# Masked graph attention with layernorm: the last row tile's transfers as 112 and 15 rows

### Which function is being tuned?

```python
q = x @ W_q.T + b_q
k = x @ W_k.T + b_k
v = x @ W_v.T + b_v
z = (q @ k.T) / sqrt(512) * adj
z = where(z == 0, -10000, z)
out = relu(softmax(z, axis=1) @ v)
return layernorm(x + out)
```

### What does the change do?

Each transfer of tile 25 (its rows of x in the first stage and again for the residual, of the adjacency, and of the output) is issued as two, of rows 0 to 111 and rows 112 to 126. The other tiles keep one transfer of 128 rows. The counts that consumers wait for are raised by 16 where there are two transfers.

```diff
+    EVEN_ROWS = LAST_ROWS // 16 * 16
...
+        def pieces(t):
+            if isinstance(t, int) and t == TILES - 1 and EVEN_ROWS < LAST_ROWS:
+                return [(0, EVEN_ROWS), (EVEN_ROWS, LAST_ROWS - EVEN_ROWS)]
+            return [(0, P)]
+
+        def landed(t, odd):
+            return 8 * (t - odd) + 16 * len(pieces(t))
+
+        ALL_X = [16 * sum(len(pieces(c)) for c in range(odd, TILES, 2)) for odd in range(2)]
...
-                sp.dma_start(x_in[odd][0:rows, :], x[bass.ds(t * P, rows), :]).then_inc(x_loaded[odd], 16)
+                for first, rows in pieces(t):
+                    sp.dma_start(x_in[odd][first:first + rows, :], x[bass.ds(t * P + first, rows), :]
+                                 ).then_inc(x_loaded[odd], 16)
...
-                sp.dma_start(adj_t[odd][0:rows, 0:N], adj[bass.ds(t * P, rows), :]).then_inc(adj_loaded[odd], 16)
+                for first, rows in pieces(t):
+                    sp.dma_start(adj_t[odd][first:first + rows, 0:N], adj[bass.ds(t * P + first, rows), :]
+                                 ).then_inc(adj_loaded[odd], 16)
...
-                sp.dma_start(out[bass.ds(t * P, rows), :], y[odd][0:rows, :]).then_inc(stored[odd], 16)
+                for first, rows in pieces(t):
+                    sp.dma_start(out[bass.ds(t * P + first, rows), :], y[odd][first:first + rows, :]
+                                 ).then_inc(stored[odd], 16)
...
-                sp.wait_ge(stored[odd], 16 * PAIRS)
+                sp.wait_ge(stored[odd], ALL_X[odd])
...
-                    act.wait_ge(adj_loaded[odd], 8 * (t - odd) + 16)
+                    act.wait_ge(adj_loaded[odd], landed(t, odd))
```

More of the change, by code:

```diff
@@ L202, in _, with load_x @@
         def _(sp):
-            def load_x(t, odd, rows, free_after):
+            def load_x(t, odd, free_after):
                 for semaphore, count in free_after:
                     wait(sp, semaphore, count)
-                sp.dma_start(x_in[odd][0:rows, :], x[bass.ds(t * P, rows), :]).then_inc(x_loaded[odd], 16)
-            def rows_of(t):
-                return LAST_ROWS if isinstance(t, int) and t == TILES - 1 else P
+                for first, rows in pieces(t):
+                    sp.dma_start(x_in[odd][first:first + rows, :], x[bass.ds(t * P + first, rows), :]
+                                 ).then_inc(x_loaded[odd], 16)
             def load_chunk(c, odd):
-                load_x(c, odd, rows_of(c), [(x_transposed, c - 1), (r_dot, c - 1)])
+                load_x(c, odd, [(x_transposed, c - 1), (r_dot, c - 1)])
             load_chunk(0, 0)
@@ L238, in load_adj @@
             def load_adj(t, odd):
-                rows = rows_of(t)
                 wait(sp, scores_taken, BLOCKS * (t - 1))
-                sp.dma_start(adj_t[odd][0:rows, 0:N], adj[bass.ds(t * P, rows), :]).then_inc(adj_loaded[odd], 16)
+                for first, rows in pieces(t):
+                    sp.dma_start(adj_t[odd][first:first + rows, 0:N], adj[bass.ds(t * P + first, rows), :]
+                                 ).then_inc(adj_loaded[odd], 16)
             def load_residual(t, odd):
@@ L248, in load_residual @@
                     free = [(x_transposed, TILES), (r_dot, TILES)]
-                load_x(t, odd, rows_of(t), free)
+                load_x(t, odd, free)
             def store(t, odd):
-                rows = rows_of(t)
                 wait(sp, y_ready, t + 1)
-                sp.dma_start(out[bass.ds(t * P, rows), :], y[odd][0:rows, :]).then_inc(stored[odd], 16)
+                for first, rows in pieces(t):
+                    sp.dma_start(out[bass.ds(t * P + first, rows), :], y[odd][first:first + rows, :]
+                                 ).then_inc(stored[odd], 16)
             def move_squares(t, odd, g):
@@ L464, in dot_r @@
                 wait(dve, r_ready, c - 1)
-                dve.wait_ge(x_loaded[odd], 8 * (c - odd) + 16)
+                dve.wait_ge(x_loaded[odd], landed(c, odd))
                 nc.vector.tensor_tensor_reduce(out=y[odd][:, :], in0=x_in[odd][:, :], in1=c_rows[:, :], scale=1.0,
@@ L582, in finish_tile @@
                 dve.wait_ge(out_taken, t + 1)
-                dve.wait_ge(x_loaded[odd], 16 * PAIRS + 8 * (t - odd) + 16)
+                dve.wait_ge(x_loaded[odd], ALL_X[odd] + landed(t, odd))
                 nc.vector.scalar_tensor_tensor(out=y[odd][:, :], in0=y[odd][:, :], scalar=0.0, in1=x_in[odd][:, :],
@@ L647, in transpose_x @@
             def transpose_x(c, odd):
-                pe.wait_ge(x_loaded[odd], 8 * (c - odd) + 16)
+                pe.wait_ge(x_loaded[odd], landed(c, odd))
                 wait(pe, xT_low, c - 1)
```

### What did one profiled run look like?

How to read it: one execution, slowest core, us unless ns; L and a number is a source line. 1 busy time by engine, 2 the same in 40 slices (tenths; PEclk the granted TensorE clock), 3 DMA queues, 4 the chain that set the end, 5 groups by cost and what they waited for, 6 DMA issues and landing times.

```text
span 1170.0 us, 16533 instructions
## 1 busy us (share of the span) xinstructions
PE 1062.7 (91%) x5348; PEld 623.1 (53%) x5348; DVE 868.0 (74%) x1522; ACT 442.0 (38%) x1026; POOL 15.5 (1%) x34
## 2 busy tenths in 40 slices
PE   7999979999999999999999999999999999306983
PEld 4555445655656556565565555655656556203551
DVE  4662788879789697896978969789788897008960
ACT  3441544533345243542445424454254542005330
POOL 0000000000000000000000000000000000000000
PEclk9999989999999999999999999999999999757996
DMA  5323231324233242333413334133332332002230
GB/s 173 88 81 109 93 106 35 118 81 122 62 112 115 81 123 58 112 103 97 123 52 116 99 103 121 51 112 100 110 91 77 103 107 62 26 27 66 56 82 12
DMA packets 97687, 104.25 MB, mean 89 GB/s; under 512 B 12804, under 2 KB 82692, under 8 KB 94337
## 3 DMA queue, kind: packets, MB, share of 16 engines
q1 hardware_dynamic: 97664, 103.96, 29.7%
HBM read 61.32 MB, written 6.81 MB: 58 GB/s over the span
## 4 chain that ended last, share of the span: by engine, by line
issue 98%; POOL 0%; POOLq 0%; DVE 0%
POOL rstd L311 0%; POOLq L309 0%; POOLq L311 0%; DVE y L592 0%; POOL identity L303 0%; POOL identity L307 0%; POOLq L307 0%; POOL eps L305 0%; POOL minus_half L304 0%; POOLq L795 0%
## 5 line engine op out<-in xcount | busy, mean ns | idle before, releaser
L643 PE MATMUL bank<-xT,G 128*128 128x512 f16 (+1 forms) x728 | 266.7, 366 | 75.1 <-DVE probs L520 69.1
L644 PE MATMUL bank<-xT,G 128*128 128x512 f16 (+1 forms) x728 | 266.6, 366 | 0.0
L645 PE MATMUL bank<-xT,G 128*128 128x512 f16 (+1 forms) x728 | 266.6, 366 | 0.0
L643 PE MATMUL bank<-V,pT 128*128 128x512 f16 x676 | 258.3, 382 | 7.5 <-DMA pT<-probs 7.5
L644 PE MATMUL bank<-V,pT 128*128 128x512 f16 x676 | 258.0, 382 | 0.0
L645 PE MATMUL bank<-V,pT 128*128 128x512 f16 x676 | 257.8, 381 | 0.0
L390 ACT ACTIVATE probs<-probs,exp_bias 128x512 f32<-128x512 f32 (+1 forms) x182 | 123.5, 679 | 336.4 <-DVE total L570 318.7
L520 DVE SCALAR_TENSOR_TENSOR probs<-bank,r_all,adj_t 128x512 f32<-128x512 f32 (+1 forms) x182 | 128.8, 708 | 75.1 <-PE bank L645 72.2
L543 DVE TENSOR_TENSOR pairs<-probs,pairs 128x512 f16<-128x512 f32 x156 | 105.5, 729 | 92.5 <-ACT pairs L317 92.4
L317 ACT ACTIVATE adj_t<-adj_t 128x512 f32<-128x512 f32 (+1 forms) x182 | 100.2, 582 | 171.6 <-DMA adj_t<-in_adj_dram 171.6
L551 DVE STREAM_TRANSPOSE probs<-pairs 128x512 uint32<-128x512 uint32 x156 | 161.0, 1112 | 0.0
(11 more groups left out here) (70 smaller groups left out, 778.6 us busy)
## 6 DMA issues: line engine op xcount, KB each, us to landing
adj_t<-in_adj_dram SPq DMA_DIRECT2D x25, 1663.5 KB, 6.8
pT<-probs SPq DMA_DIRECT2D x312, 64.0 KB, 2.0
pT<-probs SPq DMA_DIRECT2D x312, 48.0 KB, 1.9
x_in<-in_x_dram SPq DMA_DIRECT2D x50, 256.0 KB, 2.6
out_dram<-y SPq DMA_DIRECT2D x25, 256.0 KB, 2.1
adj_t<-in_adj_dram SPq DMA_DIRECT2D x1, 1650.5 KB
probs<-in_L_gnn_W_q_dram SPq DMA_DIRECT2D x4, 256.0 KB, 4.1
adj_t<-in_L_gnn_W_v_dram SPq DMA_DIRECT2D x4, 256.0 KB, 5.1
```

Of the source, the lines that this page charges most:

```text
L643: nc.tensor.matmul(dst, lhs[0], rhs[0], start=(j == 0), stop=False)
L644: nc.tensor.matmul(dst, lhs[0], rhs[1], start=False, stop=False)
L645: return nc.tensor.matmul(dst, lhs[1], rhs[0], start=False, stop=(j == n - 1))
```

### How long did it take before?

| what | before |
|---|---|
| time, median of 3 runs | 1167.68 us (1167.49 to 1170.61) |
| span of the profiled execution | 1170.0 us |
| PE busy | 1062.7 us (91%) |
| DVE busy | 868.0 us (74%) |
| ACT busy | 442.0 us (38%) |
| DMA queue q1, share of 16 engines | 29.7% |

### What did the forecast say?

The prediction took tile 25's adjacency load and output store as places where nothing but one transfer runs. It summed 1167.7 - 57 (load stall and clock) - 9 (store) = 1102 us, range 1095 to 1108.

### What happened to the run time?

Change in run time: -5.8%.

The changed kernel takes 1100.56 us (median of 4 runs, 1098.35 to 1101.88), against 1167.59 us for the kernel before in the same comparison. The ratio is 0.9415, with a 95% interval of 0.9397 to 0.9433: 67.0 us less. The span of its profiled execution is 1099.3 us. The one of before has a span of 1170.0 us, a little above that kernel's median, so the two traces differ by 70.7 us, 3.7 more than the medians.

What follows compares the result with a forecast made beforehand.

Steps and rivals of the forecast that it cites:

- 127 rows as served by one engine and 112 as spread over all: Tile 25's transfers: one DMA engine serves 127 rows, all sixteen serve 128; 112, a multiple of 16, should spread too.
- TensorE gets back all of the 55.9 us of its stall: At tile 25's adjacency load: it lands between 995 and 998 us, TensorE resumes at 1003 to 1006, all 55.9 us goes.
- Beyond that perhaps 2 us from the clock, though VectorE may keep it; 57 us in all: First scores after the stall: without the 0.50 clock perhaps 2 us more, unless nearly full VectorE keeps it; 57 us together.
- The 15 rows may go through one engine and land after 9.5 us: Small adjacency piece of tile 25: 200 KB on one engine at 27 GB/s, about 7.4 us, near 9.5 with a start.
- The store at the end gives 9 us: Tile 25's output store, 13.1 us to the end: 9.6 us saved on 254 KB, about 1 given back, so 9 us.
- The two loads of x's last rows are hidden, since no wait of note stands on them: Tile 25's x loads, first stage and residual: no wait of note stands on them, so no gain was counted.

### Why the sum came out right, and which steps missed

The main cause of the 67.0 us is the number of DMA engines that serve a transfer. The adjacency load of the last tile, 127 rows, kept the 16 engines 0.06 busy (one of sixteen) at 27 GB/s, and ScalarE resumed only 65.5 us after its issue, with VectorE and then TensorE behind it. With 112 and 15 rows the engines are near fully busy (0.88 to 1.03), and ScalarE resumes 9.9 us after the issue, 55.6 us earlier than before. The prediction had read 127 rows as served by one engine and 112 as spread over all, and both held. That it is the row count and not the number of transfers is shown by two runs: two pieces of 113 and 14 rows took 1159.89 us, with the share again at 0.06, and a single transfer of 125 rows took 1105.73 us, with 0.31 of the engines (five of sixteen) at 133 GB/s; the kernel before took 1168.26 us beside them. If each engine that serves a transfer leaves one small packet, the packets on the page fit 1 engine for 127 and 113 rows, 5 for 125, 14 for 14, 15 for 15 and 16 for 112: in each case the largest divisor of the row count up to 16. The Trainium skill states this rule in "DMA: Bandwidth & Descriptors", section "Why a DMA increments its semaphore by 16 and not by 1", with 127 partitions going to one engine; every count measured here agrees.

The steps, in order:

- *TensorE gets back all of the 55.9 us of its stall.* Right at that point: it resumed 55.5 us earlier, and 0.18 us of the wait was left.
- *Beyond that perhaps 2 us from the clock, though VectorE may keep it; 57 us in all.* Mis-sized. The half-clock matmuls after the stall did go (0.61 us to 0.39), but VectorE kept it all, as the prediction allowed: the stretch from its first work after the stall to one of TensorE's next groups of matmuls took 16.5 us before and 16.6 after, and TensorE waited 3.33 us for it there and started at half clock behind that wait. A store further on came 54.1 us earlier. With the adjacency alone in pieces the kernel went from 1168.26 to 1114.46 us: 53.8.
- *The 15 rows may go through one engine and land after 9.5 us.* They landed after 9.4, but not for that reason: the packet counts say fifteen engines. A time that fits is not yet its mechanism.
- *The store at the end gives 9 us.* Slightly small: the stretch from the last VectorE operation to the end went from 13.7 to 3.4 us, which is 10.2. The two pieces landed 2.1 and 2.0 us after their issues, and the estimate had kept about 1 us for a slow small one.
- *The two loads of x's last rows are hidden, since no wait of note stands on them.* This step, which put the term at nothing, failed for the second of them, the residual load. No engine waits for its data, but SyncE issues the last twelve transposing moves right behind it. With that load alone put back to 127 rows, issuing the moves took 10.34 us and not 7.66, and TensorE waited 1.50 us more before its last products; the time was 1102.87 against 1100.56 us, a difference within the scatter of the runs. The kernel before shows the same wait, of 3.37 us, with the clock at 0.70 in the 10 us after it. An expectation of 6 us for this load, read from that one trace, was too large: with the residual load whole the wait was 1.50 us, with the adjacency alone in pieces 1.75, and in both the clock stayed at 1.00 after it. Why it was longer before was not tried.

By the medians, then, the adjacency load is worth 53.8 us, the store 11.6 (1114.46 less 1102.87; 10.2 by the traces) and the residual load 2.3, against 57 + 9 + 0 = 66 as predicted. These three are differences along one chain of runs, so their sum of 67.7 is no check of its own, and each is uncertain by 2 to 3 us, as the runs of one kernel scatter. An overestimate of about 3 and two underestimates nearly cancelled: that the time came out within 2 us was partly luck. The load of x's last rows in the first stage was not tried alone, and the 11.6 hold it too. It held up the next issue in the same way (3.29 us before, 0.36 after), but the last adjacency load was issued at 988.16 us before and 988.21 after, so the traces show no gain from it.

### What carries over to other kernels?

Where a tile's last rows are a count with no large divisor up to 16, as the prime 127, look at the DMA share of a window in which only that transfer runs: 0.06 was one engine in sixteen here. Cut such a transfer into the largest multiple of 16 and the rest, and check the engines by the number of small packets on the page. And when judging whether a slow transfer is hidden, ask not only who waits for its data but what the same engine issues right behind it.

### What did the runs show that was not expected?

A slow transfer on one engine held up the issuing engine itself: behind a 127-row residual load, the first 48 KB move took 3.26 to 4.78 us to issue in three kernels, where 0.60 is usual, so the moves were late before they were even on their way. Behind a residual load of 125 rows, on five engines, all issues took the usual time. What holds the issue up was not tried.

The 112 and 15 rows of adjacency were slower than 128: they landed after 8.5 and 9.4 us, against a median of 6.9, though with less data. The engines were as busy (a share of 0.88 to 1.03) but moved 186 to 319 GB/s in three windows of 2 us, where the 128-row load of the tile before moved 433 GB/s at a share of 1.01 (a window of the changed kernel: busy us of PE, PEld, DVE, ACT and POOL, then clock, DMA share, GB/s):

```profile
951.00:953.00 2.00, 2.00 (x11) 0.93 (x10) 1.97 (x4) 0.13 (x1) 0.00 (x0) 1.00 1.01 433
```

Why was not tried. TensorE lost only 0.18 us to it at once, but VectorE idled 5.28 us for ScalarE behind this load, against at most 2.9 us in any such wait between 200 and 985 us, and then worked almost without a pause until TensorE's wait of 3.33 us. So a quicker load might have saved part of that wait too; no run shows it.
